# A differential-attention and mixture-of-experts block on one core: layer norms, routing and scatters in the main slots, routed tiles two to three slots

## The chip, the core and the metric

One core of one Trainium2 chip runs the whole kernel as one launch. The metric is device microseconds of an execution; the median of three executions is given. TensorE (PE), VectorE (DVE), ScalarE (ACT), GpSimd (POOL) and SyncE (SP, which only issues DMAs) each take their own instructions in program order and wait for each other through semaphores.

## The reference

The input x is (8, 512, 128). It is normalised over its last axis (xn), and the output is x + attention(xn) + mixture(xn):

```
qs, ks_ : (b, s, 8 heads, 2 maps, 8)      vs : (b, s, 8, 16)
scores = einsum('bqhif,bkhif->ibhqk', qs, ks_) * 8 ** -0.5
att    = softmax(scores[0]) - diff_weight * softmax(scores[1])
o      = einsum('bhqk,bkhe->bqhe', att, vs)
out    = (rms_normalised(o) * norm_w @ Wo.T + bo) * (1 - diff_weight)

gates  = sigmoid(xf @ Wg);  vals, idx = top_k(gates, 2);  vals /= vals.sum()
shared = silu(xf @ Ws1) * (xf @ Ws3) @ Ws2
routed = sum over the token's two experts e of w_e * (silu(xf @ We1[e]) * (xf @ We3[e])) @ We2[e]
ffn    = (shared + routed) / 3
```

There are 4096 tokens, 8 routed experts and one shared expert, of width 256. All of it is in fp32.

## The kernel before

**Slots.** The main loops of all engines run over the same slots, -12 to 133 (`LEAD = 12`, `SLOTS = 128`, `POST = 6`), with four steps `k` in each. Attention has 16 slots a batch. In a slot, PE makes four exponential scores (`score_exp`, L948, banks ST) for its own slot and four score matmuls for row maxima (`score_max`, L937, banks S) for the slot 12 further on. VectorE reduces the latter (`row_max`, L690), ScalarE takes the exponentials of the former (`exp_tile`, L511), and PE then multiplies the probabilities of the slot before with v (`weigh`, L962, bank O). The row maxima reach the exponential scores as extra rows of the operand `qop`: `max_parts`, `do_mT`, `copy_m`, and four small DMAs (`lay_m`, L216). Slots -12 to -1, the lead, have score matmuls for row maxima and no exponentials. The work that a batch has besides, one piece at a fixed slot of 16 (`other`, L1019), is: q, k and v (at 7, 8 and 10), the transposes of the maxima (6, 14), of O (1, 5, 9, 13), of the normalised output (3) and the projection (4). GpSimd unpacks O (`unpack`, L330) at 2, 6, 10, 14, and `squares` (L744) on VectorE waits for the one at 2.

**Expert tiles.** A tile is 256 tokens of one expert. There are 16 shared tiles (all tokens) and 39 routed ones. `tile_at` (L73) gives the slot of a tile: one every two slots, the shared tiles from -12 to 18, the routed tiles from 20 to 96. In its slot, at k = 3, PE does `up` (L991, the two products with We1 and We3, banks F[0] and F[1]). In the next slot ScalarE takes the tanh (`tanh_half`) and VectorE makes u behind the first row maximum and hidden behind the second (`gate_u`, `gate_hid`), and at k = 3 PE does `down` (L1007, bank F[2]). For a routed tile PE also transposes its tokens at k = 3 of the slot before (`do_xsT`, L984, into F[0]), and ScalarE copies them out at the start of the tile's slot (`copy_xsT`, L493). A PE bank of F is taken by `claim` (L853), which waits until the last user's reader is done.

**Norms and routing.** `ln_stats`, `ln_pow`, `ln_bias`, `normalise`, `do_xT`, `copy_xT`, `do_z` make xn, its transpose and the gate values of a batch. Batches 0 to 3 are done ahead of the slots, 4 to 7 in slots -12 to -9. From slot -7 on VectorE does `route`, 42 steps, each waiting for the last, two behind every row maximum; `do_prefix` on PE is part of it. It gives each token's two rows in `xs` (`slot_i`) and the expert of every tile (`jidx`). From slot -1 GpSimd scatters the tokens into `xs` with 64 indirect DMAs (`scatter`, L352), four a slot, each waiting for a row maximum. Rows of `xs` that no token takes are zero: three DMAs of the zeroed `probs` fill it first. From slot 100 GpSimd gathers the experts' outputs (`gather`, L361), three a slot; VectorE adds them (`combine`), one batch every two slots from 112.

**SP's queue** has in order: the loads, the pieces of q and k of batch 0 (`lay_half`), the fill, and then per slot `lay_half`, `lay_m`, `load_tile` (weights and tokens, three slots ahead), `store_y` and `store_out`.

Of the kernel before, what the change touches and what calls it, by code (L numbers as in the profile page):

```python
# [5 lines left out]
def differential_attention_moe_block(  # L6
# [63 lines left out]
    def tile_slot(j):  # L70
        return SH0 + 2 * j if j < SH_TILES else RT0 + 2 * (j - SH_TILES)

    def tile_at(slot):  # L73
        if SH0 <= slot < SH0 + 2 * SH_TILES:
            return (slot - SH0) // 2 if (slot - SH0) % 2 == 0 else None
        if RT0 <= slot < RT0 + 2 * RT_TILES:
            return SH_TILES + (slot - RT0) // 2 if (slot - RT0) % 2 == 0 else None
        return None

    ctx = ExitStack()  # L80
    with ctx:
# [24 lines left out]
        wrt = [sb(f"wrt{i}", [P, 3 * FF]) for i in range(NW)]  # L106
# [36 lines left out]
        eg, gate = [nT[:, i * NT * E:(i + 1) * NT * E].rearrange("p (i e) -> p i e", e=E) for i in range(2)]  # L143
        hot1, hot2 = [oT[1][:, i * NT * E:(i + 1) * NT * E].rearrange("p (i e) -> p i e", e=E) for i in range(2)]
        cand = sb("cand", [P, NT, E])
        hot = sb("hot", [P, NT, E])
        scan = [o_n[i][:, :, :].rearrange("p t (i e) -> p (t i) e", e=E) for i in range(2)]
# [20 lines left out]

        s_x = [sem(f"x_loaded{b}") for b in range(BATCH)]
# [3 lines left out]
        s_pz, s_fill, s_rset = sem("probs_zeroed"), sem("xs_filled"), sem("route_consts")  # L173
        s_ln, s_rstd, s_nb, s_xn, s_bias = sem("ln_steps"), sem("rstd_ready"), sem("nbias_ready"), sem("xn_ready"), sem("bias_added")
        s_xT, s_xTc, s_z, s_eg = sem("xT_ready"), sem("xT_copied"), sem("z_ready"), sem("gate_exp")
        s_rt, s_pre, s_sc = sem("route_steps"), sem("prefix_ready"), sem("xs_scattered")
# [20 lines left out]
        R_HOT, R_POS = 14, 33  # L197
        R_IDX1, R_IDX2, R_EXP, R_STEPS = 38, 39, 42, 42

        @block.sync  # L200
        def _(sp):
# [54 lines left out]
            sp.dma_start(woT[:, :], wo).then_inc(s_small, 16)  # L256
            load_x(2)
            load_x(3)
            sp.dma_start(wsh[:, :], wexp[E]).then_inc(s_wsh, 16)
            load_x(4)  # L260
            sp.wait_ge(s_pads, 2)
            lay_half(0, 0)
            load_x(5)
            lay_half(0, 1)
            load_x(6)
            load_x(7)
# [8 lines left out]
            n_fill = ROWS // P // 26  # L275
            for i in range(n_fill):
                sp.dma_start(xs.rearrange("(p n r) d -> n p (r d)", p=P, n=n_fill)[i],
                             probs[:, :, :].rearrange("p n s -> p (n s)")[:, 0:26 * D]).then_inc(s_fill, 16)

            for slot in range(-LEAD, SLOTS + POST):  # L280
# [13 lines left out]
                j = tile_at(slot + 3)  # L294
                if j is not None and j >= SH_TILES:
                    load_tile(j - SH_TILES)
                j = tile_at(slot - 2)
                if j is not None and j >= SH_TILES:
                    store_y(j - SH_TILES)
                if slot >= COMBINE0 and (slot - COMBINE0) % 2 == 1 and (slot - COMBINE0) // 2 < BATCH - 1:  # L300
                    store_out((slot - COMBINE0) // 2)
            store_out(BATCH - 1)
            sp.wait_ge(s_out, 16 * BATCH)

        @block.gpsimd
        def _(gp):
# [45 lines left out]
            def scatter(n):  # L352
                i, k = n // TOPK, n % TOPK
                if n == 0:
                    gp.wait_ge(s_fill, 16 * (ROWS // P // 26))
                    gp.wait_ge(s_rt, R_IDX2)
# [4 lines left out]
            def gather(n):  # L361
# [6 lines left out]
                if b == BATCH // 2 and t == 0 and k == 0:  # L368
                    gp.wait_ge(s_v, BATCH)
                G.indirect_dma_start(gbuf[b][:, k, t, :], None, ys[:, :],  # L370
                                     bass.IndirectOffsetOnAxis(ap=slot_i[:, k, QT * b + t:QT * b + t + 1], axis=0)).then_inc(s_g[b], 16)

            G.memset(qop[0][:, :, :].bitcast(f32), 0.0).then_inc(s_pads, 1)
# [7 lines left out]
            ln_pow(2)  # L381
# [21 lines left out]
            for b in range(1, BATCH):  # L403
                add_bias(b)

            scat, gath = 0, 0
            for slot in range(-LEAD, SLOTS + POST):
                b, s = slot // QUADS, slot % QUADS
                if s == 2 and 1 <= b:
                    unpack(b - 1, 3)  # L410
                if s == 3 and 1 <= b:
                    rms_pow(b - 1)
                if s in (6, 10, 14) and 0 <= b < BATCH:
                    unpack(b, (s - 6) // 4)
                if slot >= SCAT0:
# [12 lines left out]
        def _(act):  # L428
# [37 lines left out]
            def copy_O(b, g):  # L466
# [6 lines left out]
                if n == 1:  # L473
                    act.wait_ge(s_rt, R_STEPS)
# [30 lines left out]
            def copy_y(r):  # L505
                act.wait_ge(s_y, SH_TILES + r + 1)
# [4 lines left out]
            def exp_tile(slot, k):  # L511
                n = 4 * slot + k
                act.wait_ge(s_st, n + 1)
                if n == 0:
                    act.wait_ge(s_fill, 16 * (ROWS // P // 26))
                if n >= NP:
                    act.wait_ge(s_av, n - NP + 1)
                A(probs[:, n % NP, :], ST[n % 2][:, :], ACT.Exp, scale=SCALE).then_inc(s_p, 1)  # L518

            normalise(0)  # L520
            copy_xT(0)
            copy_q(0)
            copy_k(0)
            for b in range(1, EARLY):
                normalise(b)
                copy_xT(b)

            for slot in range(-LEAD, SLOTS + POST):
                b, s = slot // QUADS, slot % QUADS
                j = tile_at(slot - 2)  # L530
                if j is not None and j >= SH_TILES:
                    copy_y(j - SH_TILES)
                j = tile_at(slot)
                if j is not None and j >= SH_TILES:
                    copy_xsT(j - SH_TILES)
# [3 lines left out]
                for k in range(4):  # L539
                    if 0 <= slot < SLOTS:  # L540
                        exp_tile(slot, k)
                    if k == 1:
# [18 lines left out]
                        x = EARLY + slot + LEAD  # L561
                        if x < BATCH:
                            normalise(x)
                            copy_xT(x)
                        if x == BATCH:
                            act.wait_ge(s_z, BATCH)
                            A(eg[:, :, :].rearrange("p i e -> p (i e)"), O[:, 0:NT * E], ACT.Exp, scale=-1.0).then_inc(s_eg, 1)

        @block.vector
        def _(dve):  # L570
            V = nc.vector

            def over(col, width):
                return col.unsqueeze(2).to_broadcast([col.shape[0], col.shape[1], width])
# [24 lines left out]
            def route(n):  # L599
                max1, rank1, max2, rank2, total, inv, pos1, pos2 = [tops[:, j, :] for j in range(8)]  # L600
                if n == 0:
                    dve.wait_ge(s_eg, 1)
                    dve.wait_ge(s_rset, 6)
                elif n == 32:
                    dve.wait_ge(s_rt, n)
                    dve.wait_ge(s_pre, 1)
                elif n == 19:
                    dve.wait_ge(s_pre, 1)
# [10 lines left out]
                if n == 4:  # L619
# [495 lines left out]
```

## Time and profile before

| | us |
|---|---|
| median of 3 runs | 723.17 |
| lowest, highest | 723.09, 725.12 |
| the profiled execution | 724.65 |
| its span, first to last instruction | 722.9 |
| PE, DVE, ACT, POOL busy | 636.6, 492.3, 409.7, 213.5 |
| granted TensorE clock, mean | 0.921 |

Times in the rows below are microseconds from the start of the span, of one execution. L959 is line 959 of the kernel. PE busy includes the modelled end of each matmul, so a PE that is busy may still have room. A granted clock of 1.00 is 2.4 GHz, 0.50 is 1.2 GHz.

### The profile page before, as it was taken

The page shows a single profiled execution, that of the slowest core. Times are in us where ns is not written, and L with a number is a line of the kernel's source. Part 1 is how long each engine was busy: PE and PEld are TensorE (multiplying, and loading weights), DVE is VectorE, ACT ScalarE, POOL GpSimd, SP SyncE. Part 2 cuts the span into 40 slices and gives each one's busy share as a digit, 9 for nine tenths or more (in the row PEclk, how much of TensorE's full clock was granted, in tenths as well). Part 3 has the DMA queues.
Part 4 walks back from the last instruction along what each step waited for, and adds up shares of the span by engine and source line. Part 5 has one row for each costly group of instructions (what it writes and reads, how often), then busy time and mean ns, then how long its engine had stood idle before and what let it go on. Part 6 is the DMA issues. An engine that isn't in the chain of part 4 may idle for free.

```text
span 722.9 us, 11104 instructions
## 1 busy us (share of the span) xinstructions
PE 636.6 (88%) x3570; PEld 340.1 (47%) x3570; DVE 492.3 (68%) x1039; ACT 409.7 (57%) x799; POOL 213.5 (30%) x274
## 2 busy tenths in 40 slices
PE   6674777999999999999999999999999988886784
PEld 5552544545555455545554555455545543332222
DVE  5557677776787677767686678667776775677522
ACT  3421100566666666666666666666766665664772
POOL 3645001777750000100010001000100014777731
PEclk9566576899999999999999999999999998998997
DMA  5416002113160415142522334132424120112310
GB/s 145 134 71 244 29 0 68 52 50 110 51 168 17 158 47 155 53 127 74 129 76 97 111 90 117 56 117 86 125 71 132 47 73 26 53 51 73 93 48 16
DMA packets 41714, 62.15 MB, mean 86 GB/s; under 512 B 7032, under 2 KB 25592, under 8 KB 41272
## 3 DMA queue, kind: packets, MB, share of 16 engines
q1 hardware_dynamic: 37560, 53.04, 23.8%
q0 software_dynamic: 4096, 8.40, 4.0%
q8 instruction: 29, 0.48, 0.3%
q14 instruction: 29, 0.24, 0.1%
HBM read 27.46 MB, written 16.52 MB: 61 GB/s over the span
## 4 chain that ended last, share of the span: by engine, by line
PE 66%; DVE 16%; issue 7%; POOL 6%; ACT 3%; DMA 0%; DVEq 0%; SPq 0%; POOLq 0%; ACTq 0%
PE F L1004 16%; PE ST L959 14%; PE O L973 11%; PE F L1015 9%; PE S L945 5%; DVE rowmax L696 5%; DVE ub L718 4%; POOL xn L370 3%; DVE hid L727 3%; PE F L882 1%; PE F L934 1%; ACT xn L434 1%; POOL xT L370 1%; PE F L887 1%; PE F L988 1%
## 5 line engine op out<-in xcount | busy, mean ns | idle before, releaser
L696 DVE TENSOR_REDUCE rowmax<-S 128x1 f32<-128x512 f32 x512 | 339.2, 682 | 175.1 <-PE S L945 173.8
L518 ACT ACTIVATE probs<-ST 128x512 f32<-128x512 f32 x512 | 277.6, 594 | 85.0 <-PE ST L959 80.6
L945 PE MATMUL S<-kop,qop 62*128 62x512 f32 x512 | 204.8, 485 | 18.3 <-DVE rowmax L696 16.7
L959 PE MATMUL ST<-qop,kop 64*128 64x512 f32 x512 | 194.1, 457 | 17.0 <-ACT probs L518 14.9
L973 PE MATMUL O<-probs,vop 128*32 128x512 f32 x1024 | 139.5, 612 | 0.0
L959 PEld LDWEIGHTS ST<-qop,kop 64*128 64x128 f32 x512 | 78.2, 187 | 120.4 <-ACT probs L518 71.4
L336 POOL TENSOR_SCALAR o_inv<-o_inv,ndw 128x8 f32<-128x8 f32 x32 | 10.5, 327 | 352.4 <-DVE o_inv L742 352.1
L945 PEld LDWEIGHTS S<-kop,qop 62*128 62x128 f32 x512 | 82.6, 192 | 41.2 <-DVE rowmax L696 34.7
L358 POOL DMA_INDIRECT xs<-xn,slot_i x64 | 61.8, 966 | 76.2 <-DVE rowmax L696 64.6
L1004 PE MATMUL F<-xsT,wrt 128*128 128x256 f32 x312 | 77.8, 392 | 0.0
L1004 PEld LDWEIGHTS F<-xsT,wrt 128*128 128x128 f32 x312 | 56.1, 189 | 18.7 <-issue 12.7
L1015 PE MATMUL F<-wrt,hid 128*128 128x128 f32 x312 | 44.3, 285 | 10.7 <-DVE qparts L593 5.9
L503 ACT ACTIVATE tb<-F 128x512 f32<-128x512 f32 x55 | 32.8, 597 | 34.2 <-PE F L1004 33.3
L1015 PEld LDWEIGHTS F<-wrt,hid 128*128 128x128 f32 x312 | 37.8, 191 | 23.9 <-ACT o_all L482 9.2
L1004 PE MATMUL F<-xT,wsh 128*128 128x256 f32 x128 | 41.8, 483 | 0.0
L973 PEld LDWEIGHTS O<-probs,vop 128*32 128x32 f32 x1024 | 20.5, 108 | 43.3 <-issue 39.5
L727 DVE TENSOR_TENSOR hid<-F,ub 128x512 f32<-128x512 f32 x55 | 37.3, 679 | 0.0
L718 DVE SCALAR_TENSOR_TENSOR ub<-tb,F 128x512 f32<-128x512 f32 x55 | 37.2, 676 | 0.0
L1004 PEld LDWEIGHTS F<-xT,wsh 128*128 128x128 f32 x128 | 29.5, 243 | 10.5 <-issue 5.3
L370 POOL DMA_INDIRECT xT<-ys,slot_i x32 | 30.9, 965 | 9.3 <-issue 9.3
L370 POOL DMA_INDIRECT xn<-ys,slot_i x32 | 30.8, 962 | 9.2 <-issue 8.9
L509 ACT ACTIVATE ysb<-F 128x256 f32<-128x256 f32 x39 | 15.0, 383 | 27.9 <-PE F L1015 27.9
(131 smaller groups left out, 535.5 us busy)
## 6 DMA issues: line engine op xcount, KB each, us to landing
wrt<-in_wexp SPq DMA_DIRECT2D x39, 384.0 KB, 3.1
qop<-qparts SPq DMA_DIRECT2D x64, 128.0 KB
kop<-kparts SPq DMA_DIRECT2D x64, 128.0 KB
xs<-probs SPq DMA_DIRECT2D x3, 1664.0 KB, 9.0
xst<-xs SPq DMA_DIRECT2D x39, 128.0 KB, 3.0
ys<-ysb SPq DMA_DIRECT2D x39, 128.0 KB, 1.7
base<-in_x SPq DMA_DIRECT2D x8, 256.0 KB, 3.3
out_x<-base SPq DMA_DIRECT2D x8, 256.0 KB, 2.6
```

Source lines behind the costliest of these rows:

```text
L358: G.indirect_dma_start(xs[:, :], bass.IndirectOffsetOnAxis(ap=slot_i[:, k, i:i + 1], axis=0), xn[:, i, :], None).then_inc(s_sc, 16)
L370: G.indirect_dma_start(gbuf[b][:, k, t, :], None, ys[:, :], bass.IndirectOffsetOnAxis(ap=slot_i[:, k, QT * b + t:QT * b + t + 1], axis=0)) ...
L503: A(tb[j % 2][:, :, :].rearrange("p c t -> p (c t)"), F[0][:, :], ACT.Tanh, scale=0.5).then_inc(s_th, 1)
L518: A(probs[:, n % NP, :], ST[n % 2][:, :], ACT.Exp, scale=SCALE).then_inc(s_p, 1)
L696: V.reduce_max(rowmax[hf][:, 1 - k % 2, q // 2 % HC, (2 * q + k // 2) % QT:(2 * q + k // 2) % QT + 1], S[n % 2][:, :], AX).then_inc(s_mx, 1)
L718: V.scalar_tensor_tensor(out=ub[j % 2][:, :, :].rearrange("p c t -> p (c t)"), in0=tb[j % 2][:, :, :].rearrange("p c t -> p (c t)"), scala ...
L727: V.tensor_tensor(hid[j % 2][:, :, :].rearrange("p c t -> p (c t)"), F[1][:, :], ub[j % 2][:, :, :].rearrange("p c t -> p (c t)"), ALU.mul ...
L945: mm(S[n % 2][:, :], qop[b % 2][at:at + TERMS, c, t * P:(t + 1) * P], kop[b % 2][at:at + TERMS, c, :], start=True, stop=True, tile_positio ...
L959: mm(ST[n % 2][:, :], kop[b % 2][at:at + BAND, c, t * P:(t + 1) * P], qop[b % 2][at:at + BAND, c, :], start=True, stop=True, tile_position ...
L973: mm(O[VW * j:VW * (j + 1), :], vop[b % 2][:, t, (4 * g + j) // MAPS, :], probs[:, n % NP, :], start=(t == 0), stop=(t == QT - 1), tile_po ...
L1004: last = mm(bank[:, c * TOK:(c + 1) * TOK], weights(j)[:, at:at + P], tokens(j), start=True, stop=True)
L1015: last = mm(bank[:, i * P:(i + 1) * P], hid[j % 2][:, c, i * P:(i + 1) * P], weights(j)[:, 2 * FF + c * P:2 * FF + (c + 1) * P], start=(c ...
```

## The change

`TILE_AT` replaces the rule of two slots a tile. Thirteen shared tiles stand in slots 1, 4, 8, 11, 14, then every third to 38; the routed tiles at 42 + 3r // 2, that is 42, 43, 45, 46, 48, 49 ... 99; three shared tiles at 114, 117, 120. No tile is in the lead. Batches 0 and 1 are normalised ahead of the slots, batches 2 to 7 in slots 0, 1, 3, 4, 6, 7, with z one slot later; their transposes now use F[2], their gate values F[0]. The route steps have fixed places: 28 of 41 on VectorE at one a step `k` between slots 9 and 17, 13 on GpSimd in slots 13 and 14. Their scratch lies in the weight buffers. Scatters run three a slot from slot 17 and wait for no row maximum. The fill is 13 DMAs from a zeroed token buffer in slots 2 to 14. Gathers start at slot 102, the combines at 108, one every three slots. From score 468 on (slot 117), when no more row maxima are made, the exponential scores use the two S banks too. The order of PE, ScalarE and GpSimd within k = 3 and at the slot's start is as before.

```diff
-    SH0 = -LEAD
-    RT0 = SH0 + 2 * SH_TILES
-    GATHER0 = RT0 + 2 * RT_TILES + 2
-    COMBINE0 = SLOTS - 16
-    ROUTE0 = -7
-    SCAT0 = -1
-    EARLY = BATCH // 2
+    SH_EARLY = 13
+    SH_AT = [1, 4, 8, 11, 14, 17, 20, 23, 26, 29, 32, 35, 38, 114, 117, 120]
+    RT_AT = [42 + 3 * r // 2 for r in range(RT_TILES)]
+    TILE_AT = SH_AT[:SH_EARLY] + RT_AT + SH_AT[SH_EARLY:]
+    GATHER0 = RT_AT[-1] + 3
+    COMBINE_AT = [GATHER0 + 6 + 3 * b for b in range(BATCH - 1)]
+    LN_AT = [None, None, 0, 1, 3, 4, 6, 7]
+    PREFIX_AT = 13
+    SCAT0 = 17
+    FILL0, FILLS, FILL_ROWS = 2, 13, 6
+    RING4 = 4 * (SLOTS - LEAD + 1)
...
+        def st_bank(n):
+            return ST[n % 2] if n < RING4 or n % 4 < 2 else S[n % 2]
...
+        R_DVE = {n: 36 + n if n < 14 else 50 + n - 14 for n in range(19)} | {
+            24: 58, 25: 59, 34: 64, 35: 65, 36: 66, 37: 67, 38: 68, 39: 69, 40: 70}
+        R_POOL = {n: 13 if n < 24 else 14 for n in (19, 20, 21, 22, 23, 26, 27, 28, 29, 30, 31, 32, 33)}
...
+                if FILL0 <= slot < FILL0 + FILLS:
+                    sp.dma_start(xs.rearrange("(p n r) d -> n p r d", p=P, n=FILLS)[slot - FILL0],
+                                 xst[0][:, 0:1, :].to_broadcast([P, FILL_ROWS, D])).then_inc(s_fill, 16)
...
                 if slot >= SCAT0:
-                    for i in range(4):
+                    for _ in range(3):
                         if scat < TOPK * NT:
-                            gp.wait_ge(s_mx, 4 * (slot + LEAD) + 1 + i)
                             scatter(scat)
...
+            def copy_prefix():
+                act.wait_ge(s_pre, 1)
+                act.wait_ge(s_rset, 6)
+                A(wrt_all[:, 7 * NT * E:9 * NT * E], F[0][:, :], ACT.Copy).then_inc(s_pc, 1)
...
+                else:
+                    bank = claim(2, s_xTc, b + 1)
...
             def do_z(b):
+                bank = O if b < 2 else claim(0, s_eg, b)
...
+                if n >= RING4 + 4:
+                    pe.wait_ge(s_p, n - 3)
+                elif n >= RING4 + 2:
+                    pe.wait_ge(s_mx, 4 * SLOTS)
+                elif n >= 2:
                     pe.wait_ge(s_p, n - 1)
...
                     if k == 3:
                         j = tile_at(slot - 1)
                         if j is not None:
                             down(j)
-                        j = tile_at(slot + 1)
-                        if j is not None and j >= SH_TILES:
-                            do_xsT(j - SH_TILES)
+                        x = norm_at(slot)
+                        if x is not None:
+                            do_xT(x)
+                        r = routed(tile_at(slot + 1))
+                        if r is not None:
+                            do_xsT(r)
                         j = tile_at(slot)
                         if j is not None:
                             up(j, 0)
                             up(j, 1)
```

## Rows read from the trace of the kernel before

**Rows 1.** The page, granted clock in 40 slices of the span, tenths of full.
```profile
PEclk9566576899999999999999999999999998998997
```
**Rows 2.** Windows by stage: length, then busy us (count) of each engine, clock, DMA.
```profile
28.60:126.35 97.75, 67.80 (x213) 43.95 (x213) 66.00 (x143) 15.31 (x31) 22.04 (x22) 0.62 0.21 77
126.35:324.82 198.47, 191.30 (x1137) 102.12 (x1136) 147.19 (x278) 127.31 (x246) 74.04 (x93) 0.99 0.30 89
324.82:592.25 267.43, 258.93 (x1579) 138.62 (x1578) 191.57 (x364) 180.98 (x361) 23.49 (x47) 1.00 0.31 95
592.25:709.40 117.15, 94.31 (x493) 36.76 (x494) 67.36 (x168) 72.97 (x137) 74.44 (x87) 0.94 0.20 53
```
**Rows 3.** Timeline, a norm in the lead: start, duration, engine, line, instruction, [idle before].
```profile
35.06 0.86 DVE L579 BATCH_NORM_STATS2 stats<-base 128x6 f32<-128x128 f32 x4
...
38.78 1.65 ACT L434 ACTIVATE xn<-base,nbias,rstd 128x128 f32<-128x128 f32 x4 [2.32 <-DVE nbias L588]
...
40.57 1.09 PE L872 MATMUL ST<-ident,xn 128*128 128x128 f32 x4 [2.40 <-ACT xn L434]
```
**Rows 4.** Timeline, slots 32 and 33: a routed tile's slot and the next.
```profile
276.75 0.50 PE L959 MATMUL ST<-qop,kop 64*128 64x512 f32 x1
...
279.08 1.99 PE L1004 MATMUL F<-xsT,wrt 128*128 128x256 f32 x8
279.11 1.08 ACT L518 ACTIVATE probs<-ST 128x512 f32<-128x512 f32 x2
...
281.00 0.50 PE L959 MATMUL ST<-qop,kop 64*128 64x512 f32 x1
...
284.20 1.13 PE L1015 MATMUL F<-wrt,hid 128*128 128x128 f32 x8 [0.19 <-DVE hid L727]
...
285.48 0.50 PE L959 MATMUL ST<-qop,kop 64*128 64x512 f32 x1
```
**Rows 5.** Timeline of PE, first score of slots 104 and 105.
```profile
617.00 0.50 PE L959 MATMUL ST<-qop,kop 64*128 64x512 f32 x1 [0.74 <-DMA qop<-mrows]
...
620.21 0.50 PE L959 MATMUL ST<-qop,kop 64*128 64x512 f32 x1 [0.61 <-ACT probs L518]
```
**Rows 6.** Timeline of SP's queue: pieces of k of batch 0, rows of maxima.
```profile
16.65 2.52 SPq L214 DMA_DIRECT2D kop<-kparts  x4
...
612.91 2.56 SPq L222 DMA_DIRECT2D qop<-mrows  x4
```
**Rows 7.** Timeline, a score matmul at the low clock and its row maximum.
```profile
116.97 0.79 PE L945 MATMUL S<-kop,qop 62*128 62x512 f32 x1 [0.24 <-DVE rowmax L696]
...
117.80 0.69 DVE L696 TENSOR_REDUCE rowmax<-S 128x1 f32<-128x512 f32 x1 [0.29 <-PE S L945]
```
**Rows 8.** Windows, the 16 slots from 20 to 35.
```profile
218.49:294.53 76.04, 73.67 (x449) 39.49 (x449) 55.04 (x106) 51.16 (x102) 6.62 (x13) 1.00 0.30 91
```
**Rows 9.** Groups by line: shapes, count, busy, mean ns, idle before and what ended it.
```profile
L358 POOL DMA_INDIRECT xs<-xn,slot_i x64 | 61.8, 966 | 76.2 <-DVE rowmax L696 64.6 <-issue 11.6
...
L338 POOL TENSOR_TENSOR o_sc<-o_all,o_inv 128x256 f32<-128x256 f32 x32 | 20.3, 634 | 2.7
...
L654 DVE TENSOR_TENSOR o_n<-o_n 128x256 f32<-128x256 f32 x5 | 2.1, 418 | 0.1
```
**Rows 10.** Two waits of PE in the timeline, and three windows (columns as rows 2).
```profile
594.38 0.50 PE L945 MATMUL S<-kop,qop 62*128 62x512 f32 x1 [1.14 <-DVE rowmax L696]
...
683.49 0.50 PE L959 MATMUL ST<-qop,kop 64*128 64x512 f32 x2 [1.34 <-DMA qop<-mrows]
...
595.60:602.40 6.80, 6.54 (x27) 3.04 (x24) 2.80 (x7) 3.28 (x6) 5.24 (x6) 0.50 0.18 48
604.40:650.00 45.60, 38.36 (x220) 15.68 (x220) 32.70 (x61) 30.10 (x58) 31.32 (x38) 1.00 0.16 41
683.49:709.40 25.91, 21.04 (x109) 6.76 (x110) 5.29 (x18) 18.83 (x36) 9.80 (x13) 1.00 0.19 54
```
**Rows 11.** Timeline of VectorE, its wait for the unpack of slot 114.
```profile
661.05 0.29 DVE L751 CUSTOM_DVE_ANT_0 sq<-o_n 128x128 f32<-128x128 f32 x1 [3.10 <-POOL o_n L345]
```

More of the change, by code:

```diff
@@ L68, in differential_attention_moe_block, with routed, shared, norm_at @@
     ys = nc.dram_tensor("ys", (ROWS, D), f32, kind="Internal").ap()
-    def tile_slot(j):
-        return SH0 + 2 * j if j < SH_TILES else RT0 + 2 * (j - SH_TILES)
     def tile_at(slot):
[L74 to L78, printed above, removed]
+        return TILE_AT.index(slot) if slot in TILE_AT else None
+    def routed(j):
+        return j - SH_EARLY if j is not None and SH_EARLY <= j < SH_EARLY + RT_TILES else None
+    def shared(j):
+        if j is None or routed(j) is not None:
+            return None
+        return j if j < SH_EARLY else j - RT_TILES
+    def norm_at(slot):
+        return LN_AT.index(slot) if slot in LN_AT else None
     ctx = ExitStack()
@@ L414, in _ @@
                     unpack(b, (s - 6) // 4)
+                for n in range(R_STEPS):
+                    if R_POOL.get(n) == slot:
+                        route(n)
                 if slot >= SCAT0:
-                    for i in range(4):
+                    for _ in range(3):
                         if scat < TOPK * NT:
-                            gp.wait_ge(s_mx, 4 * (slot + LEAD) + 1 + i)
                             scatter(scat)
@@ L805, in _ @@
                 j = tile_at(slot - 2)
-                if j is not None and j < SH_TILES:
-                    add_shared(j)
-                x = EARLY + slot + LEAD
-                if x < BATCH:
+                i = shared(j)
+                if i is not None:
+                    add_shared(j, i)
+                x = norm_at(slot)
+                if x is not None:
                     ln_stats(x)
@@ L813, in _ @@
                         row_max(slot + LEAD, k)
-                    if slot >= ROUTE0:
-                        for _ in range(2):
-                            if step < R_STEPS:
-                                route(step)
-                                step += 1
+                    for n in range(R_STEPS):
+                        if R_DVE.get(n) == 4 * slot + k:
+                            route(n)
                     n = (slot + LEAD) // 8 - 1
@@ L826, in _ @@
                         gate_hid(j)
-                    if k == 0 and x < BATCH:
+                    if k == 1 and x is not None:
                         ln_bias(x)
@@ L976, in weights @@
             def weights(j):
-                return wsh if j < SH_TILES else wrt[(j - SH_TILES) % NW]
+                r = routed(j)
+                return wsh if r is None else wrt[r % NW]
             def tokens(j):
-                if j < SH_TILES:
-                    return xT[:, j // 2, j % 2 * TOK:j % 2 * TOK + TOK]
-                return xsT[(j - SH_TILES) % 2][:, :]
+                r, i = routed(j), shared(j)
+                if r is None:
+                    return xT[:, i // 2, i % 2 * TOK:i % 2 * TOK + TOK]
+                return xsT[r % 2][:, :]
             def do_xsT(r):
@@ L1007, in down @@
             def down(j):
-                if j < SH_TILES:
-                    bank = claim(2, s_ysh, j + 1)
+                r = routed(j)
+                if r is None:
+                    bank = claim(2, s_ysh, shared(j) + 1)
                 else:
-                    bank = claim(2, s_yc, j - SH_TILES + 1)
+                    bank = claim(2, s_yc, r + 1)
                 pe.wait_ge(s_hid, j + 1)
```

273 lines of the change are left out of this document (128 added, 145 removed).

## The prediction

> **What bounds the kernel now.** I read the page's forty slices first: the granted clock is poor in the first sixth of the span and nearly full behind it [rows 1]. Then I cut the span at slot borders (a slot's border is its first score matmul) [rows 2]. The reader is to see four stages. The lead (slots -12 to -1) takes 97.75 us with the clock at 0.62. Slots 0 to 41 take 198.47 us and slots 42 to 98 take 267.43 us, both with PE busy about 97% at full clock. Slots 99 to 127 take 117.15 us, PE 81%. The timeline inside them gives the length of single slots.
>
> In the lead the chain statistics, power, bias, normalise, transpose holds PE: statistics start at 35.06, normalise at 38.78 for 1.65 us, the transpose only at 40.57 [rows 3]. A tile slot of the main part has two forms. U, the slot that ends with the up matmuls: they start at +2.33 (279.08 - 276.75) and take 1.92, until 281.00, so 4.25 [rows 4]. D, the slot after it: VectorE does row max, u, row max, hidden, so down, released by hidden, starts at +3.20 (284.20 - 281.00) although PE has nothing else left; with down (1.13) and the next tokens' transposes it is 4.48 [rows 4], without those about 4.25. A slot without a tile, E, is held by the exponentials: 617.00 to 620.21, 3.21, with 0.61 of waiting for one [rows 5]. So a tile costs only about 2.0 to 2.2 us above two empty slots: this matters, because it is the price at which the lead's tiles come back.
>
> **Part 1, start and lead.** Six shared tiles, six layer norms, 42 route steps leave. First slot: PE no longer stands behind z(2) and z(3) (scores start at 28.60 [rows 2]); it waits for the q and k pieces instead, issued until 19.17 [rows 6]. A similar group of four small copies, issued from 612.91 to 615.47, let PE go at 617.00 [rows 5, 6], 1.5 us later; with larger pieces I take 22 (21 to 25). In a lead slot only four score matmuls and four row maxima are left. At the low clock a matmul issued at 116.97 gave its row max at 117.80 [rows 7], so matmul 0.83 + reduction 0.62 + release 0.1 = 1.55 for one of two banks, 3.1 a slot; at the high clock the four reductions alone bound it, some 2.5. PE is sparse, I take 3.1: 37.2. q, k, v and the transposes of the maxima remain, some 1 to 2 us each: 5.3. Slot 0 starts at 22 + 42.5 = 64.5 against 126.35: **-61.8** (bounds -70 and -48).
>
> **Part 2, slots 0 to 41** (before 198.47 with 21 tiles). Now 13 tiles in a pattern U, D, E: 4.25 + 4.25 + 3.25, about 11.8, times 13 = 153.4, and three more E, 9.8: 163.2. The fixed extras (transposes of O, q, k, v, projection) are 76.04 - 8 x (4.25 + 4.48) = 6.2 a batch [rows 8], most hidden in D; in E and U they show more: 19 over 2.6 batches. Norms (slots 0, 1, 3, 4, 6, 7): the transpose came 5.51 after the statistics, 3.72 of it up to normalise with VectorE late for the bias [rows 3]; with VectorE free for it I take 3.0, and the transpose stands at +4.8; so E becomes 5.5 and U after an E, whose statistics start early, 6.3; with z in the slots behind +15. Route steps: on VectorE 28, of 0.42 for 128x256 [rows 9], one of them longer, four a slot in slots 9 to 13 on top of 2.5 of maxima and 1.3 of a tile: +7. GpSimd's 13 steps (0.63 for 128x256 [rows 9], half of them small) are a chain of some 8 us within slots 13 to 15, where VectorE steps wait on it in order: inside the 7 (1 to 14). The 64 scatters no longer wait for row maxima: 0.97 and 0.3 of issue each [rows 9], 81 us and five unpacks, lie within 17 to 38, off the path; if they were late they would hold the first routed tile at slot 42, there are some 15 us of room. The fill's three DMAs become 13, beside everything. The clock: PE will idle 1 to 3 us in each norm slot; where it falls, the matmuls take nearly twice as long: +8. Sum 212.2: **+13.7** (-5 to +30).
>
> **Part 3, slots 42 to 98** (before 267.43): 38 tiles in 19 groups of three slots. *First slot*: transposes of the second tile's tokens are put into bank F[0] ahead of up of the first tile, and up takes the same bank, so it now waits for ScalarE's copy of those tokens. That copy stands in ScalarE's order behind all four exponentials of the slot: in slot 32, where a copy of O stood before them, the last two end at 280.19 - 276.75 = +3.44 [rows 4], and some 0.15 earlier without one; copy 0.3 to 0.4, release 0.1: up starts at +3.75 and not +2.7. Slot 5.65. Behind it on PE everything of the next slot is queued, so nothing fills the hole. *Second slot*: down of the first tile at +3.2 as in a D, 1.1, then up of the second, 1.92: 6.2. *Third slot*: a D with transposes, 4.47. Group 16.3, times 19 = 309.7; extras some 20 (those that fall in a second or third slot hide as in D): 329.7: **+62.3**. Without the new wait the first slot is 4.65 and the stage 311. If PE had no holes at all, 2.35 x 3 + 2 x 3.4 = 13.9 a group, the stage is 284. Above, if the hole lets the clock fall, up costs up to 1.9 more.
>
> **Part 4, slots 99 to 127 and the end.** Slots 99, 100 lose the low clock of 595.6 to 602.4 [rows 10]: -3. Three shared tiles come in at 114, 117, 120: up at 114 is hidden in the wait of 115 (GpSimd comes late to the unpack behind its gathers, VectorE waited 3.10 for it [rows 11]; the same 36 gathers lie between that unpack and the one of slot 102 now), the rest +6.5. From slot 117 exponentials use four banks: a score no longer waits for the exponential two before it (0.61 [rows 5]), but the weighted sums still hold the next pair: 11 slots by 0.4 = -4.4 (0 to -7). Sum **-1**. The last 13.5 stay: 28 gathers in place of 22 follow the unpack, 7.6 us, and there is more room than that.
>
> **Sum.** 722.9 - 61.8 + 13.7 + 62.3 - 1 = 736.1 of span. The profiled run's own time is 724.65, 1.75 more than the span; the median of the three is 723.17, 1.5 less than that run. So 736.1 + 1.75 - 1.5 = 736.
>
> **The clock, by the page.** In 604.4 to 650 PE was busy 84% with a wait for ScalarE in nearly every slot, and was granted 1.00; after a wait of 1.14 us at 594.38 it was granted 0.50 from 595.6 to 602.4, and after one of 1.34 at 683.49 it kept 1.00 up to 709.40 [rows 10]. The Trainium skill, "TensorE: Matmul & The Clock Gate", section "A second HAM failure mode: psum-queue depth-cycling", says that short idles between groups of matmuls, frequent enough, make the clock swing between its two levels. By it every first slot of a group would run partly slow; the first and the last speak against it, the second for it.
>
> **Rivals.** (1) *Faster: PE packs.* What I call holes are bridged, because exponentials and hid run ahead when PE is the late one, and the group costs 13.9 to 15.3. Price 19 x 1.0 to 2.4 = 19 to 46: 690 to 717, say 705. It decides once the first slot is under 4.9. For it: PE busy 97% now. Against: the order of ScalarE's instructions is fixed, and down starts 0.14 behind hid in D. (2) *The clock swings.* The new hole of 1.0 us is near the 1.14 that cost the clock [rows 10]. Up at nearly twice its 1.92 and slow scores add 2 to 3 us to perhaps half of the groups: 19 to 30 us, 760. (3) *The lead does not shrink so far*, a slot of 4.5 instead of 3.1 since copies of q, k, maxima rows gate it: +17, 753; against it, those have 20 us of room.
>
> **Chances.** Forecast 0.50 (its own range 722 to 750), rival 1 0.25, rival 2 0.15, rival 3 0.10. What this kernel's times can tell from no change is 0.3%, 2.2 us. Faster: rival 1 nearly whole and 0.04 of the forecast, 0.28. Same: 0.06. Slower: 0.66. The range of 8 in 10 reaches into rivals 1 and 2: 704 to 765.
>
> **What would show it.** Right: first exponential score at about 64; slots 42, 45, 48 at 5.6 with up waiting for the xsT copy of ScalarE, slots 43, 46 at 6.2, 44 and 47 at 4.5; slots 42 to 98 near 330; granted clock 1.00 there. Wrong: slots 42 to 98 under 300 (rival 1); granted clock under 0.9 there (rival 2); slot 0 after 75 (rival 3). If slots 0 to 8 take less than 40 us, my price of the norms is wrong.

## The result and the profile after

The changed kernel takes 744.49 us (median of 10 runs, 741.48 to 747.21), the kernel before, in runs on the same chips, 725.18 us (10 runs, 723.09 to 728.18). The ratio is 1.0267, with a 95% interval from 1.0242 to 1.0291: slower, on the side that was forecast and inside the range; the forecast was 736. The profiled run took 739.44 us with a span of 737.6, where the sum had 736.1 of span; it is faster than all ten runs counted above.

The page after, engines and granted clock (compare the table before and [rows 1]):
```profile
PE 645.0 (87%) x3570; PEld 334.6 (45%) x3570; DVE 482.8 (65%) x1025; ACT 409.4 (56%) x806; POOL 218.7 (30%) x287
...
PEclk9555898999999999999999999999999999999998
```
Windows by stage, columns as in [rows 2]: the lead, slots 0 to 41, slots 42 to 98, then on to within 14 us of the end:
```profile
21.30:66.35 45.05, 37.80 (x66) 15.42 (x66) 32.21 (x53) 2.38 (x4) 2.28 (x8) 0.50 0.25 77
66.35:278.39 212.04, 189.80 (x1064) 95.52 (x1064) 155.44 (x353) 129.36 (x253) 98.23 (x118) 0.95 0.27 81
278.39:607.45 329.06, 295.65 (x1762) 165.20 (x1762) 204.29 (x391) 193.69 (x391) 23.91 (x48) 0.99 0.32 97
607.45:724.00 116.55, 104.84 (x557) 45.04 (x556) 72.60 (x174) 75.03 (x143) 74.34 (x87) 0.96 0.21 56
```
The lead fell from 97.75 to 45.05 us and begins 7.3 earlier. Slots 0 to 41 went from 198.47 to 212.04, slots 42 to 98 from 267.43 to 329.06. In that third stage PE has 36.7 us more to do (295.65 against 258.93) and stands idle for 33.4 instead of 8.5: about 25 us of new holes. Its longest waits after (window 278 to 607; engine, tensor, line, waited for, us in total, times, longest):
```profile
PE F L1024 <- ACT xsT L534: 16.8, 19, 1.0
PE F L1036 <- DVE hid L746: 6.1, 30, 0.3
PE F L1036 <- DVE base L783: 3.4, 2, 1.7
PE F L1036 <- DVE kparts L642: 2.4, 2, 1.2
PE F L1036 <- DVE qparts L638: 2.3, 2, 1.2
```
The first did not exist before: 19 waits, one in each group of three slots. The waits of down for the hidden values were 3.6 us before. The last three rows are waits of down for bank F[2], until VectorE has taken the projection or a piece of k or q out of it: 8.1 us, against 3.5 before. These waits are nearly all of the 25 us. The timeline after, slots 48 to 50 (first, second and third slot of a group):
```profile
312.78 0.49 PE L977 MATMUL ST<-qop,kop 64*128 64x512 f32 x1
...
315.11 0.44 PE L1008 MATMUL F<-ident,xst 128*128 128x128 f32 x2
315.15 1.08 ACT L553 ACTIVATE probs<-ST 128x512 f32<-128x512 f32 x2
316.10 0.41 ACT L534 ACTIVATE xsT<-F 128x256 f32<-128x256 f32 x1
...
316.56 1.99 PE L1024 MATMUL F<-xsT,wrt_all 128*128 128x256 f32 x8 [1.02 <-ACT xsT L534]
...
318.49 0.49 PE L977 MATMUL ST<-qop,kop 64*128 64x512 f32 x1
...
321.68 1.13 PE L1036 MATMUL F<-wrt_all,hid 128*128 128x128 f32 x8 [0.20 <-DVE hid L746]
322.64 1.89 PE L1024 MATMUL F<-xsT,wrt_all 128*128 128x256 f32 x8
...
324.47 0.50 PE L977 MATMUL ST<-qop,kop 64*128 64x512 f32 x1
...
327.67 1.13 PE L1036 MATMUL F<-wrt_all,hid 128*128 128x128 f32 x8 [0.19 <-DVE hid L746]
...
328.95 0.49 PE L977 MATMUL ST<-qop,kop 64*128 64x512 f32 x1
```
The reader is to see the copy of the second tile's tokens (L534) start only when the exponentials (L553) are through, and the up matmuls (L1024), which need nothing of that copy but its bank, start behind it. From border to border the slots are 5.71, 5.98 and 4.48 us.

Slot starts of every profiled run give this table. Times are in us. A slot's start is here its first score matmul for a row maximum (up to slot 115), which comes at most 0.4 us behind the first exponential score. The parts do not add up to the span to the last tenth.

| kernel | first score | lead | slots 0-8 | 9-41 | 42-98 | 99-114 | 115-end | span |
|---|---|---|---|---|---|---|---|---|
| before | 28.6 | 97.8 | 43.1 | 155.4 | 267.6 | 65.6 | 64.9 | 722.9 |
| after | 21.3 | 45.1 | 55.2 | 156.8 | 329.1 | 71.1 | 59.1 | 737.6 |
| e1_f2 | 21.6 | 45.1 | 56.3 | 158.5 | 310.4 | 69.7 | 61.3 | 722.8 |
| e2_ufirst | 21.6 | 45.1 | 60.4 | 153.6 | 318.5 | 71.1 | 59.1 | 729.4 |
| e3_f2_ufirst | 20.8 | 45.1 | 62.5 | 150.5 | 300.2 | 69.7 | 61.2 | 710.0 |
| e4_before_ufirst | 28.8 | 81.9 | 42.5 | 154.1 | 259.8 | 63.3 | 64.8 | 695.1 |
| e5_noring | 21.4 | 45.1 | 56.4 | 158.5 | 330.7 | 69.7 | 62.5 | 744.2 |
| e6_lead4 | 21.5 | 60.6 | 49.2 | 159.1 | 329.1 | 71.1 | 59.0 | 749.6 |
| e7_normlead | 21.4 | 59.9 | 39.5 | 156.8 | 330.6 | 69.7 | 59.7 | 737.6 |
| e10_two_slots | 21.5 | 64.2 | 46.5 | 163.9 | 283.5 | 68.5 | 61.7 | 709.7 |
| e8_all | 21.2 | 62.4 | 43.9 | 158.0 | 274.7 | 68.3 | 59.8 | 688.3 |

So the change gained 7.3 + 52.7 = 60.0 ahead of slot 0, lost 13.5 in slots 0 to 41 and 61.6 in slots 42 to 98 (by the windows), and from slot 99 on is even (130.2 against 130.5). The experiments ask mainly what the 61.6 are made of. Each of them has one trace. The profiled run of the changed kernel is its fastest, so gains by spans and gains by medians can differ by some us.

### The profile page after: what moved, and what is told of

Read it like the earlier page. It is cut to its first block, busy times and chain, and to the rows that moved or that the text cites. A ratio compares the mean times of both kernels' runs of the same rounds, so it can differ in the third digit from the quotient of the medians.

```text
span 737.6 us, 11125 instructions
## 1 busy us (share of the span) xinstructions
PE 645.0 (87%) x3570; PEld 334.6 (45%) x3570; DVE 482.8 (65%) x1025; ACT 409.4 (56%) x806; POOL 218.7 (30%) x287
## 4 chain that ended last, share of the span: by engine, by line
PE 63%; DVE 20%; issue 9%; ACT 5%; SPq 1%; DMA 1%; POOL 0%; DVEq 0%; ACTq 0%
PE F L1024 14%; PE O L991 13%; PE ST L977 12%; DVE rowmax L715 8%; PE F L1036 8%; PE S L960 6%; DVE ub L737 3%; DVE hid L746 3%; ACT probs L553 2%; PE F L933 2%; PE F L901 1%; ACT xn L475 1%; PE F L892 1%; PE F L896 1%; DVE base L796 1%
## 5 line engine op out<-in xcount | busy, mean ns | idle before, releaser
L553 ACT ACTIVATE probs<-ST 128x512 f32<-128x512 f32 x490 | 265.9, 594 | 95.6 <-PE ST L977 92.3
L960 PE MATMUL S<-kop,qop 62*128 62x512 f32 x512 | 220.4, 501 | 20.7 <-DVE rowmax L715 13.4
L977 PE MATMUL ST<-qop,kop 64*128 64x512 f32 x490 | 187.6, 459 | 12.7 <-ACT probs L553 10.2
L991 PE MATMUL O<-probs,vop 128*32 128x512 f32 x1024 | 148.1, 628 | 0.0
L352 POOL TENSOR_SCALAR o_inv<-o_inv,ndw 128x8 f32<-128x8 f32 x32 | 10.6, 331 | 345.8 <-DVE o_inv L761 345.6
L1024 PE MATMUL F<-xsT,wrt_all 128*128 128x256 f32 x312 | 77.3, 392 | 16.8 <-ACT xsT L534 16.8
L1024 PEld LDWEIGHTS F<-xsT,wrt_all 128*128 128x128 f32 x312 | 57.3, 194 | 28.1 <-ACT xsT L534 21.3
L1036 PE MATMUL F<-wrt_all,hid 128*128 128x128 f32 x312 | 45.3, 289 | 16.0 <-DVE hid L746 6.1
L1036 PEld LDWEIGHTS F<-wrt_all,hid 128*128 128x128 f32 x312 | 38.6, 194 | 28.4 <-issue 7.0
L1024 PE MATMUL F<-xT,wsh 128*128 128x256 f32 x128 | 31.7, 390 | 0.0
L337 POOL TENSOR_TENSOR rstd<-ve,half 128x4 f32<-128x4 f32 x8 | 8.1, 1018 | 71.0 <-DVE ve L629 71.0
```

Source lines behind the costliest of these rows:

```text
L553: A(probs[:, n % NP, :], st_bank(n)[:, :], ACT.Exp, scale=SCALE).then_inc(s_p, 1)
L960: mm(S[n % 2][:, :], qop[b % 2][at:at + TERMS, c, t * P:(t + 1) * P], kop[b % 2][at:at + TERMS, c, :], start=True, stop=True, tile_positio ...
L977: mm(st_bank(n)[:, :], kop[b % 2][at:at + BAND, c, t * P:(t + 1) * P], qop[b % 2][at:at + BAND, c, :], start=True, stop=True, tile_positio ...
L991: mm(O[VW * j:VW * (j + 1), :], vop[b % 2][:, t, (4 * g + j) // MAPS, :], probs[:, n % NP, :], start=(t == 0), stop=(t == QT - 1), tile_po ...
L1024: last = mm(bank[:, c * TOK:(c + 1) * TOK], weights(j)[:, at:at + P], tokens(j), start=True, stop=True)
L1036: last = mm(bank[:, i * P:(i + 1) * P], hid[j % 2][:, c, i * P:(i + 1) * P], weights(j)[:, 2 * FF + c * P:2 * FF + (c + 1) * P], start=(c ...
```

## Experiments

**e1_f2: the bank of the tokens.** The transposes of a second tile's tokens go to bank F[2] instead of F[0], so up need not wait for their copy.
```
-                bank = claim(0, s_xtc, r + 1)
+                bank = claim(2 if r % 2 else 0, s_xtc, r + 1)
```
(and the copy reads the same bank.)

> Changed kernel, but the tokens of every second routed tile (odd r, whose slot follows a tile's slot) are transposed into bank F[2] in place of F[0], so up of the tile before no longer waits for ScalarE's copy. My theory (the wait is 1.02 us in each of 19 groups and nothing else ends the slot): the first slot of a group goes from 5.5-5.7 to 4.6-4.7, slots 42 to 98 from 329 to 310-313, time 744 to 725-728. Rival 'the hole is filled anyway' (row maxima or exponentials end the slot next): no change within 3 us. Rival 'the clock': if the 1 us hole also costs clock, more than 19 us come back and the granted clock of the stage rises.

Measured: 727.45 us (723.33 to 731.15, 10 runs), ratio to before 1.0051 (1.001 to 1.0092): 17 us less than the changed kernel. The timeline of e1_f2, first slot of the same group:
```profile
316.29 1.89 PE L1024 MATMUL F<-xsT,wrt_all 128*128 128x256 f32 x8
...
316.99 0.41 ACT L534 ACTIVATE xsT<-F 128x256 f32<-128x256 f32 x1
```
and its window of slots 42 to 98:
```profile
281.46:591.90 310.44, 289.75 (x1762) 163.63 (x1762) 204.40 (x391) 193.97 (x391) 23.93 (x48) 1.00 0.35 103
```
The copy now runs beside up, and up has no idle time in brackets. PE's count of matmuls is the same (1762), and the stage is 18.7 us shorter. Slot 48 is 4.44 instead of 5.71, 49 and 50 are unchanged (5.99, 4.47). That settles the first slot, and rival 1 with it: the hole was not bridged. The 18.7 us are not quite the 16.8 of the waits. Sixteen of the 19 first slots became 1.0 to 1.3 us shorter, 17.9 in all. Those at 72, 84 and 87 gained nothing: the transposes of the tokens (L1008) now wait for F[2], which holds a piece of k or q or the projection:
```profile
PE F L1008 <- DVE base L783: 1.7, 1, 1.7
PE F L1008 <- DVE kparts L642: 1.2, 1, 1.2
PE F L1008 <- DVE qparts L638: 1.2, 1, 1.2
```
And slot 52, a second slot, took 8.00 instead of 9.68: the clock, which fell there in the kernel after, stayed at 1.00.

**e2_ufirst: VectorE's order.** u of a tile (`gate_u`) goes ahead of the slot's first row maximum; the wait of the first slot stays.
```
                 for k in range(4):
+                    if k == 0 and tile_at(slot - 1) is not None:
+                        gate_u(tile_at(slot - 1))
                     if slot + LEAD < SLOTS:
                         row_max(slot + LEAD, k)
...
-                    if j is not None and k == 0:
-                        gate_u(j)
```

> Changed kernel, VectorE makes u ahead of the slot's first row maximum in place of behind it. My theory (down waits for the chain row max, u, row max, hid): down starts at about +2.5 in place of +3.2, so the second and third slot of a group and each slot after a shared tile lose 0.6 us where nothing else stands in the slot; 38 + 16 slots, less a third whose transposes of O fill the hole: 20 to 28 us, 744 to 716-724. Rival 'PE is the bound': PE is 97% busy by the profile in the stage, then nothing comes back, under 4 us.

Measured: 727.7 us (722.66 to 733.02, 10 runs), ratio 1.005 (1.0011 to 1.0089). The timeline of e2_ufirst, second slot of the group:
```profile
320.52 0.68 DVE L746 TENSOR_TENSOR hid<-F,ub 128x512 f32<-128x512 f32 x1
...
321.67 1.16 PE L1036 MATMUL F<-wrt_all,hid 128*128 128x128 f32 x8
...
324.36 0.69 DVE L737 SCALAR_TENSOR_TENSOR ub<-tb,F 128x512 f32<-128x512 f32 x1 [1.39 <-ACT tb L540]
```
Down no longer waits for the hidden values, and u stands ahead of the row maximum. Slot 49 shrank by 0.24 (5.74, PE's own work and the transposes of O fill it), slot 50 by 0.60 (3.88): the hole of a D was real, but most of the gain is in the third slot. Slots 42 to 98 gave 10.6 us and slots 9 to 41 3.2, while slots 0 to 8, where the norms are, lost 5.2. By the medians the edit is worth 16.8 us, by the spans 8.2; its profiled run, 731.18, is among its slowest. Either is less than was expected (20 to 28). In the slots 42 to 98 PE's waits for hidden went from 30 (6.1 us) to 14 (3.0 us):
```profile
PE F L1024 <- ACT xsT L534: 16.8, 19, 1.0
PE F L1036 <- DVE hid L746: 3.0, 14, 0.3
```
The wait of the first slot is untouched, so the two holes are separate. In slots 0 to 8 the granted clock was 0.77, against 0.85 after, and PE was busy for 54.0 us instead of 48.7 with the same work; the loss is there. Why the clock was lower was not tested.

**e3_f2_ufirst: both.** If bank and order are two separate holes, their gains add.

> Both edits in the changed kernel. My theory: two different holes in different slots, so the gains add: 744 - 18 - 24 = 702 (695 to 710), and this beats the kernel before (725). Rival 'one bound under both' (PE at its own pace after the first): 720 or more.

Measured: 709.5 us (703.23 to 711.83, 4 runs), ratio 0.9769 (0.9689 to 0.9848). The window of slots 42 to 98:
```profile
278.89:579.11 300.22, 284.37 (x1761) 161.73 (x1761) 209.03 (x391) 193.94 (x391) 23.91 (x48) 0.99 0.36 107
```
In the stage the gains are 18.7 and 10.6 alone, 28.9 together: they add. The layout of the change, slower by 2.7% as it stands, is faster by 2.3% with two small edits. The 709.5 lie at the upper end of the 695 to 710 expected.

**e4_before_ufirst: the order alone, in the kernel before.** The same edit of `gate_u`, nothing of the change.

> The kernel before the change, u made ahead of the slot's first row maximum. My theory: 55 slots with a down, of which those with a transpose of O gain nothing: some 28 main slots by 0.6 us, 12 to 18 us, 725 to 707-713. Rival 'PE is the bound' in the kernel before, where PE was 97% busy: under 3 us.

Measured: 700.53 us (696.92 to 702.09, 5 runs), ratio 0.9687 (0.9624 to 0.9749). This is more than expected, and not where I looked for it: slots 42 to 98 gave 7.8 us, the lead 15.9. Half of the latter is one slot, -9 (16.08 to 8.31). The timeline of the kernel before in it:
```profile
55.51 7.35 POOL L328 TENSOR_TENSOR base<-base,bo_row 128x512 f32<-128x512 f32 x6
55.56 7.33 DVE L588 SCALAR_TENSOR_TENSOR nbias<-mv,rstd 128x4 f32<-128x4 f32 x1
...
62.81 0.68 DVE L696 TENSOR_REDUCE rowmax<-S 128x1 f32<-128x512 f32 x1
```
and of e4_before_ufirst:
```profile
54.31 0.15 DVE L588 SCALAR_TENSOR_TENSOR nbias<-mv,rstd 128x4 f32<-128x4 f32 x1
...
54.44 8.59 POOL L328 TENSOR_TENSOR base<-base,bo_row 128x512 f32<-128x512 f32 x7
```
The same VectorE operation on 128x4 took 0.15 us when it started 0.13 ahead of GpSimd's adds, and 7.33 when it started 0.05 behind them. With u moved up it comes first. So this part of the gain is a side effect, not the hole that the edit was made for. The rest of the lead's gain I did not take apart.

**e5_noring: the four banks of the last slots, taken away.**
```
-            return ST[n % 2] if n < RING4 or n % 4 < 2 else S[n % 2]
+            return ST[n % 2]
```
(with the matching wait, `s_p` at n - 1, for every score from the third on.)

> Changed kernel without its four-bank part: exponential scores use the two ST banks to the end. My theory (from slot 117 the four banks save 0.4 us in each of 11 slots): 744 to 748-749, slots 115 to the end 59.1 to 63-64. Rival 'the weighted sums hold the pairs, four banks save nothing': within 1 us of the changed kernel.

Measured: 748.18 us (746.02 to 749.96, 4 runs), ratio 1.0317 (1.0274 to 1.0359). Window from slot 115 to the end of e5_noring, and of the kernel after:
```profile
681.73:744.22 62.49, 47.29 (x253) 21.02 (x252) 27.39 (x92) 34.72 (x65) 34.71 (x42) 0.94 0.19 56
```
```profile
678.55:737.64 59.09, 47.28 (x253) 20.37 (x252) 27.33 (x87) 34.17 (x65) 34.03 (x41) 0.95 0.21 58
```
PE's work is the same, 47.3; the banks are worth 3.4 us in this window (forecast -4.4), 3.7 by the medians. They pay for part of the three shared tiles that now stand behind slot 113.

**e6_lead4: four shared tiles back into the lead.** Tests what a tile costs there and what it frees.
```
-    SH_AT = [1, 4, 8, 11, 14, 17, ...
+    SH_AT = [-11, -8, -5, -2, 14, 17, ...
```

> Changed kernel with four of the shared tiles (those of batches 0 and 1) back in the lead, in slots -11, -8, -5, -2; slots 1, 4, 8, 11 have none. It undoes a part of 'no expert work in the lead'. My theory (a tile in the lead costs 3.6 + 2.0 us of PE at half clock on top of slots of 3.15, some 5 us; in a main slot it costs 2.0 above the empty slots, a little more where the clock is low): lead 45 to 63-66, slots 0 to 41 down by 8 to 12, together +8 to +12: 744 to 752-756. Rival 'tiles keep the clock up, the lead is the cheap place': lead +8 or less, time 741 or less.

Measured: 748.02 us (744.73 to 751.4, 4 runs), ratio 1.0291 (1.0241 to 1.0341). Windows of the lead and of slots 0 to 8:
```profile
21.45:82.02 60.57, 50.42 (x129) 27.10 (x130) 38.16 (x64) 4.76 (x8) 2.12 (x8) 0.61 0.23 73
82.02:131.25 49.23, 40.91 (x223) 20.59 (x222) 33.36 (x102) 35.39 (x78) 15.04 (x15) 0.87 0.23 70
```
The lead is 15.5 us longer, 3.9 a tile, and slots 0 to 8, which lost the tiles of 1, 4 and 8, only 6.0 shorter; slots 9 to 41 did not shrink (+2.3). So in this trace the four tiles are better off in the main slots, and moving them out of the lead was a sound part of the change. By the profiled spans it is worth 12 us, by the medians 3.5: with 4 runs here, the profiled one their slowest and that of the changed kernel its fastest, I take the direction and not the size. The expected 752 to 756, a lead of 63 to 66 and a gain of 8 to 12 in slots 0 to 41 (3.7 came) were all missed; a tile in the lead cost 3.9 and not 5.

**e7_normlead: the norms back into the lead.**
```
-    LN_AT = [None, None, 0, 1, 3, 4, 6, 7]
+    LN_AT = [None, None, -12, -11, -9, -8, -6, -5]
```

> Changed kernel with layer norms of batches 2 to 7 in lead slots -12, -11, -9, -8, -6, -5 in place of 0, 1, 3, 4, 6, 7; no tile in the lead, everything else unchanged. My theory (a norm makes its slot about 5.5 us wherever it is, 2.4 more than an empty slot of the lead and 2.3 more than one of the main part): lead 45 to 60-63, slots 0 to 8 from 55 to 37-40, sum within 4 us of the changed kernel. Rival 'norms cost more beside exponentials, since ScalarE holds both': 5 to 15 us faster than the changed kernel. Rival 'the chain of norms bound the lead before, not the tiles': lead over 75.

Measured: 741.37 us (739.4 to 745.67, 4 runs), ratio 1.0234 (1.0184 to 1.0285). Windows of the lead and of slots 0 to 8:
```profile
21.35:81.25 59.90, 45.82 (x137) 26.36 (x137) 40.68 (x105) 16.32 (x40) 15.82 (x20) 0.53 0.19 58
81.25:120.76 39.51, 37.21 (x189) 18.01 (x189) 28.38 (x49) 24.50 (x45) 1.40 (x3) 0.91 0.39 114
```
The lead has 14.8 us more, slots 0 to 8 15.7 less; the two spans are equal (737.6), and by the medians this kernel is 3.1 us faster than the changed one. So moving the norms out of the lead bought nothing. They cost slots 0 to 8 15.7 us, and that holds what they cost in clock: it was 0.91 there in this run and 0.85 after.

**e10_two_slots: the lead of the change without its packing.** Norms in the lead, routing and scatters 12 slots earlier, all tiles out of the lead, and never more tiles than one in two slots where there is room: 14 shared tiles in slots 1 to 27, the routed ones from slot 29 to 99, the last two shared at 115 and 119.
```
-    SH_AT = [1, 4, 8, 11, 14, 17, 20, 23, 26, 29, 32, 35, 38, 114, 117, 120]
-    RT_AT = [42 + 3 * r // 2 for r in range(RT_TILES)]
+    SH_AT = [1 + 2 * i for i in range(14)] + [115, 119]
+    RT_AT = [29 + 70 * r // 38 for r in range(RT_TILES)]
```
(`SH_EARLY` 14, `PREFIX_AT` 1, `SCAT0` 5, `FILL0` -10, `LN_AT` as in e7; where two neighbouring slots both hold a tile, the tokens of the second use F[2].)

> Changed kernel with the tiles laid out anew: layer norms of batches 2 to 7 in the lead, route steps, prefix and scatters 12 slots earlier, fill from slot -10, fourteen shared tiles in slots 1, 3 ... 27 and two at 115, 119, routed tiles from 29 to 99 mostly two slots apart (six pairs of neighbours, whose second takes F[2] for its tokens). No tile in the lead, u behind the first row maximum as in both kernels. My theory (the lead without tiles saves some 33 us, the change lost it by packing routed tiles and by running norms and route steps beside tiles): lead 62 to 68, slots 0 to 98 near the kernel before's 466 (470 to 485), time 700 to 712, faster than the kernel before. Rival 'tiles cost in the main part what they cost in the lead': 720 or more.

Measured: 711.34 us (710.89 to 711.61, 4 runs), ratio 0.9804 (0.977 to 0.9838). Its window of slots 42 to 98:
```profile
296.09:579.55 283.46, 268.50 (x1628) 144.62 (x1627) 196.14 (x375) 183.78 (x367) 22.61 (x45) 0.99 0.32 97
```
Again no tile in the lead, and no groups of three: 45.6 us less than after in the stage, with 134 matmuls less in it, since eight of the routed tiles now stand ahead of it. So this is not the packing alone: the tiles are spread over 13 slots more, and several things were changed at once. The lead is 19 longer with the norms and routing. The time came as expected, but slots 0 to 98 took 493.9 where 470 to 485 were expected: against the kernel before, the shorter lead and earlier start give 40.7 us, and slots 0 to 98 take 27.8 of it back.

**e8_all: e10_two_slots with u first.**

> As e10_two_slots, and u ahead of the slot's first row maximum. My theory (the gain of that order in slots 42 to 98 was 8 us at two slots a tile, and a few more in 0 to 41): 10 to 14 us below e10_two_slots, 686 to 700; below all kernels so far. Rival: the two overlap and it ends within 4 us of e10_two_slots.

Measured: 693.41 us (690.1 to 695.83, 6 runs), ratio 0.9561 (0.9529 to 0.9594), the fastest here and 4.4% under the kernel before. The window of slots 42 to 98:
```profile
285.46:560.20 274.74, 263.04 (x1629) 142.90 (x1628) 199.40 (x375) 183.75 (x367) 22.57 (x45) 0.99 0.33 101
```
PE is busy 96% of the stage at nearly full clock. It is 17.9 us below e10_two_slots, more than the 10 to 14 expected. Against e4 (0.9687) the new layout adds 1.3%; the other way round, the layout alone gives 2.0% (e10_two_slots) and the order 2.5% on top. Either way more than half of the 4.4% is the order of one VectorE instruction.

## Why the prediction held, step by step

**Part 1, right.** Slot 0 came at 66.3 (64.5 forecast), the first score at 21.25 (22). Plain lead slots took 3.15 (3.1); the excess of 2.6 over the forecast lead is mostly in the slots with q, k, v and transposes: -9 4.90, -8 5.50, -6 5.27, -2 3.94. The timeline after shows the chain that the 3.1 was made of, score, row maximum, score:
```profile
22.83 1.39 PE L960 MATMUL S<-kop,qop 62*128 62x512 f32 x2 [0.78 <-DVE rowmax L715]
...
23.65 1.29 DVE L715 TENSOR_REDUCE rowmax<-S 128x1 f32<-128x512 f32 x2 [0.28 <-PE S L960]
...
24.40 1.39 PE L960 MATMUL S<-kop,qop 62*128 62x512 f32 x2 [0.18 <-DVE rowmax L715]
```
Two scores in 1.57 us (24.40 - 22.83), as the 1.55 of the sum. Rival 3 is refuted.

**Part 2, right in sum.** 212.0 against 212.2. Slots 0 to 8 took 55.2, and e7 puts 15.7 of it on the norms and the clock that they cost. A norm in a full slot, from statistics to transpose, after:
```profile
84.65 0.86 DVE L624 BATCH_NORM_STATS2 stats<-base 128x6 f32<-128x128 f32 x4
...
87.12 0.16 DVE L633 SCALAR_TENSOR_TENSOR nbias<-mv,rstd 128x4 f32<-128x4 f32 x1
...
87.32 1.65 ACT L475 ACTIVATE xn<-base,nbias,rstd 128x128 f32<-128x128 f32 x4 [1.50 <-DVE nbias L633]
...
89.11 0.71 PE L886 MATMUL F<-ident,xn 128*128 128x128 f32 x4 [1.37 <-ACT xn L475]
```
4.46 us, against 5.51 in [rows 3]; normalise starts 2.67 after the statistics, near the 3.0 that I took. The norm slots 0, 3 and 6, without a tile, took 6.11, 5.55 and 5.47 (forecast 5.5), slots 1 and 4, with one, 7.22 and 7.79 (6.3). The clock was 0.50 up to 75.87, then three times more for 3.4 us until 130.5. But the sum has 15 for the norms and 8 for the clock beside them, and e7's 15.7 holds both. As an estimate from the prediction's own slot lengths, its terms come to some 61 us for slots 0 to 8 and 151 for slots 9 to 41, where 55.2 and 156.8 came. Two misses of some 6 us cancel, and that the sum is within 0.2 is luck. Why slots 9 to 41 took longer, the route steps (7) or something else, no run separates.

**Part 3, right, and the term that decided.** Group 5.71 + 5.98 + 4.48 = 16.17 in slots 48 to 50, against 5.65 + 6.2 + 4.47 = 16.32; stage 329.1 against 329.7. The cause of the first slot was named and e1 took it out alone. Of the three first slots named as a sign, only 48 came at the length of 5.6; 42 and 45, with other work in them, took 7.28 and 6.12. The second slot is a little shorter than 6.2. What is over 19 such groups is 21.9 us, against 20 for the extras, and it is large where a projection or a piece of q or k falls into a first or second slot: slot 52 took 9.68, 55 and 88 7.44. In slot 52 after:
```profile
340.13 1.12 DVE L783 SCALAR_TENSOR_TENSOR base<-F,o_ss,base 128x128 f32<-128x128 f32 x4
...
341.31 1.37 PE L1036 MATMUL F<-wrt_all,hid 128*128 128x128 f32 x8 [1.71 <-DVE base L783]
```
Down needs bank F[2], which the projection holds until VectorE has added it: the same kind of wait for a bank as the one forecast, at a place I had not worked out. Behind it the clock was 0.50 from 342.1 to 345.5.

**Part 4, right in sum by luck** (-0.3 against -1). The banks gave 3.4 by e5 instead of 4.4. Slots 99 and 100 were to gain 3 and took 0.9 more: down waited 1.69 us for bank F[2] at 618.47, as in slot 52, and the clock was 0.50 from 618.6 to 622.0. And the wait in slot 115, which I took to stay, went away: the slot took 6.42 instead of 10.35. The timeline of the kernel before has in it:
```profile
663.20 0.79 PE L945 MATMUL S<-kop,qop 62*128 62x512 f32 x1 [4.34 <-DVE rowmax L696]
```
There GpSimd's unpack ended at 661.0, 3.1 us into the slot, with VectorE waiting for it [rows 11]; after, it ended at 676.5, 2.0 us ahead of slot 115, and the longest such wait of PE in the slot was 0.46.

**Rivals.** Rival 1 (PE packs) is refuted by the 19 waits and by e1. Rival 2 (the clock swings in every group) is refuted: 0.99 in the stage, one fall in it, after the 1.71 of slot 52, none after the 19 waits of up to 1.0.

**What was off.** The step from the profiled run to the median: I took the -1.5 us of the kernel before over, and it was +5. The other runs of the changed kernel had a mean clock of 0.925 to 0.934, the profiled one 0.938. So 736 is 8.5 under the median, of which 1.5 is the sum and nearly all the rest this step. What makes the clock differ between runs of one kernel, I can't say.

**Where the gain went.** Of the 61.6 us that slots 42 to 98 gave back, 18.7 is the bank claim (e1). VectorE's order costs 10.6 there after (e2) and 7.8 before (e4), so it makes up only some 3 of the difference. With neither, the stage is 300.2 (e3_f2_ufirst) against 259.8 (e4_before_ufirst): 40.4 are left for the ten more tiles, 4.0 a tile. The prediction's first remark, 2.0 to 2.2 a tile, is for one tile in two slots and not for packed ones; its sum for the groups already had more. By these two windows PE is busy for 30.1 us more and idle for 10.3 more; 8.7 of the idle time is in waits for bank F[2] (12.2 against 3.5). No run takes those out, so that moving them would bring the time back is not shown.

## What to carry to other kernels

When two pieces of work are put into one slot, list the banks each of them claims and who releases them: here PE waited for a bank in all 19 groups, though it needed nothing of the data in it. Then look at what else uses the bank that you move to: three of the 19 waited there again. Put the operation whose result the bottleneck engine waits for ahead of those that have slack, before moving work about; here one such swap was worth 3.1% (a good quarter of it the side effect in slot -9) and the move on top of it 1.3%. And price moved work at the place where it lands: six norms cost 15 us in the lead and 16 in the slots.

## What the hardware showed that I had not expected

A VectorE operation on 128x4 took 7.33 us beside six GpSimd adds of 1.2 us each, and ended with the last of them, within 0.05 us; in e4_before_ufirst it took 0.15. Where another of these operations met a single add, in e4_before_ufirst at 37.83, it took 1.14 us and ended with that add, within 0.05 us. The Trainium skill, "SBUF — State Buffer", section "SBUF: two separate sides", says that a VectorE operation with two inputs in SBUF and a GpSimd operation share a pair of ports as an exclusive lock, held for a whole instruction. The traces agree that VectorE is blocked fully, and to the end of a single add. But VectorE did not get in between adds that followed each other without a gap: it was blocked through six of them.

In the kernel after, the clock went to 0.50 after a wait of PE of 1.14 us in slot 35, as in [rows 10]:
```profile
242.88 0.60 PE L960 MATMUL S<-kop,qop 62*128 62x512 f32 x1 [1.14 <-DVE rowmax L715]
```
(0.50 from 243.1 to 246.5), and after 1.71 at 341.31 and 1.69 at 618.47. It did not fall after 1.34 at 683.49 before, nor after nineteen of up to 1.0, nor after two as long as those that cost it, at 435.56 and here:
```profile
254.17 0.49 PE L1036 MATMUL F<-wsh,hid 128*128 128x128 f32 x2 [1.70 <-DVE base L783]
```
In e1_f2 the wait of slot 52 was 1.69 (at 339.85) and the clock stayed at 1.00. So the length of the wait before it does not tell whether the clock falls. And it stayed at 0.50 through the whole lead after, 45 us in which PE by the profile was busy 84%, mostly with score matmuls of 62 of 128 rows.
